# Denominators behind the fourth value tile, key tiles with a bias last, first maximum pair behind the first score tile

### What is the reference?

```python
x = x + xattn(ctx, mask, layernorm(x))     # 16 heads of 64
#   keys and values from concat(layernorm(ctx), lat): 154 + 512 rows
#   sim = (q * SCALE) @ k.T; sim -= max(sim); masked context rows -> -inf
#   softmax over the 666 keys, @ v, @ Wo
x = x + ffn(layernorm(x))                  # 16 experts of 64, 4 groups, top 2 groups, top 4 experts
#   h = silu(x @ w1) * (x @ w3), weighted sum of h @ w2, plus one shared expert
```

### What does the change do?

The key tiles are numbered anew: the four without bias come first, then the two with a bias. The row maxima's first pair is issued behind the first score tile, no longer ahead of it. The first group of value tiles has four tiles, so the denominators are issued behind the fourth tile and ahead of the last two. The split call of `next_max` issues the same products in the same order. The order of the key tiles is that of the exponentials, of the sum and of the values too.

```diff
-KEY_AT = [0] + [RW + P * t for t in range(KT - 1)]
+KEY_AT = [RW + P * t for t in range(1, KT - 1)] + [RW, 0]
...
             act.wait_ge(st_done, u * STU + n + 1)
-            bias = {0: dict(bias=kbias[:, 1, b:b + 1]), 1: dict(bias=kbias[:, 0, b:b + 1])}.get(n, {})
+            bias = {0: dict(bias=kbias[:, 1, b:b + 1]), RW: dict(bias=kbias[:, 0, b:b + 1])}.get(KEY_AT[n], {})
...
-        FIRST_J, LAST_J = range(KT - 1), range(KT - 1, KT)
+        FIRST_J, LAST_J = range(KT - 2), range(KT - 2, KT)
...
-            max_scores(u + 1, other, 0)
-
             pe.wait_ge(k_lo, u + 2)
             pe.wait_ge(rows_out, u + 1)
             score_tile(u, par, 0)
+            max_scores(u + 1, other, 0)
...
-            next_max(u + 1, other, (2, 3))
+            next_max(u + 1, other, (2,))
+            next_max(u + 1, other, (3,))
             score_tile(u, par, 3)
```

### What did one profiled run look like?

One profiled execution on the slowest core, in us unless ns is written; L12 is line 12 of the kernel. 1 busy time (PEld: TensorE's weight loads), 2 busy tenths in 40 slices (PEclk: granted clock), 3 DMA queues, 4 the chain that ended last, 5 costly groups with the idle time before them and its releaser, 6 DMA issues.

```text
span 370.2 us, 5741 instructions
## 1 busy us (share of the span) xinstructions
PE 347.7 (94%) x2105; PEld 210.6 (57%) x2105; DVE 257.5 (70%) x440; ACT 177.5 (48%) x224; POOL 214.0 (58%) x126
## 2 busy tenths in 40 slices
PE   0679999999999999999999999999999999989996
PEld 0257474747474747474747474747474645456562
DVE  5897885848484848484848484848484856478664
ACT  2158472727272727272727272727272566138230
POOL 3356979876767667676767575858584842500000
PEclk9999999999999999999999999999999999999999
DMA  6610000000000000100000000000000000420062
GB/s 142 211 35 16 7 16 14 18 28 2 28 2 28 2 28 2 28 2 28 2 28 2 28 3 28 4 26 7 9 7 9 7 2 9 160 70 2 4 196 90
DMA packets 13696, 12.32 MB, mean 33 GB/s; under 512 B 2260, under 2 KB 10952, under 8 KB 13672
## 3 DMA queue, kind: packets, MB, share of 16 engines
q1 hardware_dynamic: 13384, 11.92, 10.6%
q10 hardware_dynamic: 288, 0.07, 0.1%
HBM read 11.39 MB, written 0.59 MB: 32 GB/s over the span
## 4 chain that ended last, share of the span: by engine, by line
PE 85%; DVE 6%; ACT 6%; issue 1%; DMA 1%; POOL 1%; DVEq 0%
PE psS L979 22%; PE psX L989 21%; PE psX L953 6%; PE psS L946 5%; ACT PR L419 5%; PE psX L999 4%; PE psX L1018 4%; PE psS L923 3%; PE psX L910 2%; PE psS L928 2%; PE psX L912 2%; PE psX L911 2%; PE psX L967 2%; PE psS L989 1%; PE psS L930 1%; PE psS L929 1%
## 5 line engine op out<-in xcount | busy, mean ns | idle before, releaser
L353 POOL TENSOR_TENSOR SUM<-SUM,PR 128x1024 f32<-128x1024 f32 x62 | 147.2, 2374 | 5.8
L649 DVE TENSOR_REDUCE nm<-psX 128x2 f32<-128x672 f32 x128 | 104.6, 853 | 15.7 <-PE psX L953 14.5
L348 POOL TENSOR_TENSOR SUM<-PR 128x1024 f32<-128x1024 f32 x16 | 38.4, 2397 | 83.4 <-ACT PR L419 71.2
L989 PE MATMUL psX<-PR,V 128*64 128x512 f32 x360 | 83.2, 596 | 0.0
L419 ACT ACTIVATE PR<-psS,kbias 128x1024 f32<-128x1024 f32 x32 | 34.0, 1113 | 93.0 <-PE psS L979 92.9
L419 ACT ACTIVATE PR<-psS 128x1024 f32<-128x1024 f32 x64 | 65.5, 1027 | 12.5 <-PE psS L979 11.5
L629 DVE STREAM_TRANSPOSE dturn<-psX 128x512 f32<-128x512 f32 x15 | 10.8, 717 | 62.7 <-PE psX L999 62.7
L989 PEld LDWEIGHTS psX<-PR,V 128*64 128x64 f32 x360 | 24.6, 137 | 45.2 <-issue 45.2
L953 PE MATMUL psX<-KH,QH 64*128 64x336 f32 x256 | 40.9, 354 | 2.6 <-DVE nm L649 1.1
L979 PE MATMUL psS<-QH,KH 64*128 64x512 f32 x192 | 40.2, 414 | 2.2 <-ACT PR L419 0.2
L953 PEld LDWEIGHTS psX<-KH,QH 64*128 64x128 f32 x256 | 24.0, 184 | 27.0 <-issue 13.2
(11 more groups left out here) (183 smaller groups left out, 481.3 us busy)
## 6 DMA issues: line engine op xcount, KB each, us to landing
PR<-comb_rows SPq DMA_DIRECT2D x32, 128.0 KB, 3.0
wqk<-in_wqkv SPq DMA_DIRECT2D x16, 128.0 KB, 2.1
wv<-in_wqkv SPq DMA_DIRECT2D x16, 64.0 KB, 1.7
wop<-in_wo SPq DMA_DIRECT2D x16, 64.0 KB, 1.8
w1s<-in_w SPq DMA_DIRECT2D x1, 544.0 KB, 6.1
w3s<-in_w SPq DMA_DIRECT2D x1, 544.0 KB, 7.8
x_tok<-in_xt SPq DMA_DIRECT2D x2, 256.0 KB, 3.5
acc<-in_xT SPq DMA_DIRECT2D x1, 512.0 KB, 8.4
```

The costliest lines, as they stand in the source:

```text
L348: nc.gpsimd.tensor_tensor(s[:, :, :], pr[:, 0], pr[:, 1], ALU.add).then_inc(sum_step if tiles > 2 else sum_done, 1)
L353: nc.gpsimd.tensor_tensor(s[:, :, :], s[:, :, :], pr[:, t], ALU.add)\
L649: nc.vector.tensor_reduce(nm2[:, n // 2, n % 2, :], psX[n % 2][:, :].rearrange("p (h n) -> p h n", h=2)[:, :, 0:HALF], AX.X, ALU.max, nega ...
L989: last = nc.tensor.matmul(value_bank(u)[cols, :], V[par][:, j, cols], PR[par][:, j, h, :], start=j == 0, stop=j == KT - 1)
```

### How fast was the old version?

| | |
|---|---|
| time, median of 3 | 372.02 us (371.96 to 373.08) |
| the profiled execution: its time / its span | 371.98 us / 370.2 us |
| TensorE busy | 347.7 us, 94% |
| VectorE busy | 257.5 us, 70% |
| GpSimd busy | 214.0 us, 58% |
| ScalarE busy | 177.5 us, 48% |
| exponential with bias (mean of 32) | 1113 ns |
| exponential without bias (mean of 64) | 1027 ns |
| chain that ended last, by engine | PE 85%, DVE 6%, ACT 6%, issue 1%, DMA 1%, POOL 1% |

### What did the forecast say?

TensorE was taken as the bound at 18.3 us a unit, the change closing a loop through GpSimd's sum of 18.34 us. 372.0 + 0.5 (13 units) + 0.8 (last unit) = 373.3 us, range 371.2 to 374.6.

### Faster or slower?

Change in run time: +1.3%.

The changed kernel took 377.58 us (median of 4 runs, 377.46 to 377.67) against 371.99 us before (median of 4, 371.94 to 373.08): a ratio of 1.013, 95% interval 1.0111 to 1.015. It is slower by 5.6 us, outside the predicted range.

A forecast was written before the change was run, and what follows sets the result against it.

The forecast's parts named there:

- the sum of losses: Whole kernel: 372.0 us before, plus some 0.5 over 13 units and 0.8 in the last, gives 373.3 us.
- TensorE is the bound before the change: Attention stage: one unit takes 18.3 us, with TensorE's matmuls following each other almost without a gap.
- The gap behind the first maximum pair closes, the second exponential ends 0.26 us earlier: Score tiles: 0.35 us of maximum pair leaves the chain, two exponentials lose some 0.1 us each; about 0.26 us earlier.
- The denominators meet the sum: a loop of 18.34 us against 18.30: Denominators, moved 0.86 us earlier, meet GpSimd's sum: 5.77 + 0.24 refill + 12.29 + 0.04 signal, together 18.34 us.
- All units alike: Attention units: some 0.5 us lost over 13 units; only the last charged separately, some 0.8 us for one value tile.
- The later maximum pair comes before VectorE has normalised: VectorE, start of a unit: the later maximum pair should still come before it has finished normalising; no size given.
- Strongest way out: no refill, short wait, 370.2 us: Wait for GpSimd's sum: unit 18.1 us, 13 units give back 2.6, last takes 0.8; 370.2 us; chance of faster 0.17.

The follow-up runs named there:

- the kernel with the shorter sum: The whole change, with GpSimd adding five exponential tiles instead of six in the first 15 units: 368.78 us, ratio 0.9889.
- the second profile of the same kernel: Profile from running the whole change once more, unaltered, beside the kernel before on one chip: 377.61 us against 371.84, ratio 1.0133.

### Why was the prediction wrong?

It had the direction and the mechanism, but not the size: 1.3 us forecast, 5.6 us measured, about 4.4 of it due to the change. The step that failed is the sum of losses: 0.04 us a unit was charged where 0.20 was lost, and the longer steps into the second and the last unit were not charged at all. The main cause is GpSimd's sum. The denominators, issued one value tile earlier, always wait for it, and the loop from the sum over the denominators, two value tiles and two score tiles back to the exponential that starts the next sum takes 18.49 us a unit, where TensorE alone needs 18.04 and the kernel before took 18.29. With the denominators put back and the rest of the change kept the kernel took 369.24 us; with nothing but the denominators moved, 378.81 us; with the whole change and one addition less on GpSimd in each unit, 368.78 us, while the same addition less left the kernel before at 371.58 us and its unit at 18.29.

- **"TensorE is the bound before the change": right.** The shorter sum left the unit of the kernel before at 18.29 us.
- **"The gap behind the first maximum pair closes, the second exponential ends 0.26 us earlier": right as a mechanism, the size was too large.** From the denominators to the end of the second exponential the kernel with the denominators moved alone takes 6.24 us on average, with the whole change 6.07: 0.17 us, not 0.26. The maximum pair's 0.26 us is saved, but the first score matmul behind the value tiles then takes the 0.11 us by which its own pair lags (0.34 us to the next pair of products, where 0.23 is usual), which the maximum pair had borne. The missing bias gives the two exponentials 0.02 us together (2.12 to 2.10), not 0.2: without the bias the second waits for its score tile.
- **"The denominators meet the sum: a loop of 18.34 us against 18.30": this is the step that failed in size.** The loop measured 18.48 in the unit read and 18.49 on average. From the exponential to the denominators it is 12.41 us and not 12.33: the step from the last addition to TensorE takes 0.15 us, where 0.04 had been taken from a wait for ScalarE. To the second exponential it is 6.07 us and not 6.01, and that this half came so near is luck, as three of its terms were off and nearly cancel. It began at 5.17 us, since the start of the denominators was read from the chain of waits (154.45); their first product starts at 154.28 in TensorE's timeline, so the way was 5.33 us on average, and the sum was ready 0.66 us ahead of its use and not 0.8. The gain was 0.17 us and not 0.26. And TensorE needs only 0.05 us more behind the wait, not 0.24: with the whole change and the shorter sum, where nothing waits, this way is 6.02 us. The missing 0.14 us are small beside either half, but they are the whole difference of two loops that nearly tie: 0.2 us a unit instead of 0.04, 2.5 us over twelve units where 0.5 was forecast for thirteen.
- **"All units alike": wrong at both ends.** From the first to the second denominators 0.42 us was lost: before the change the sum ended only 0.4 us ahead of its use there (62.49 against 62.88). GpSimd's five additions take 12.5 us in the first two units and 12.4 in the sum that the last unit waits for, since they lie 0.14 us apart, where it is 0.08 in the twelve between, whose sum takes 12.2; why is not shown. Into the last unit, which has no key or query projection, the denominators had started 0.14 us behind the sum already. The prediction said that they couldn't move up and charged one value tile behind them (0.8, measured 0.85). It overlooked that the value tile behind the previous unit's denominators lengthens the way into that last sum as well: another 0.75 us.
- **"The later maximum pair comes before VectorE has normalised": it didn't.** VectorE idles 0.52 us ahead of its first maxima. That costs nothing: the whole change with the shorter sum idles alike (0.51 us) and is some 3.8 us faster than the kernel before, group by group.
- **"Strongest way out: no refill, short wait, 370.2 us":** the loop was longer than the sum of its rows instead of shorter. The other 1.2 us of the 5.6 was not foreseen and is not the change's: either kernel takes one of two times, some 1.5 us apart, for a stretch near the start in which TensorE runs slower. All four first runs of the changed kernel were at the upper one, three of four of the kernel before at the lower.

How near TensorE's own work would have come can be read too. In the kernel with the shorter sum the denominators start 3.48 us behind the first of the four value tiles (129.73 to 133.21), in the changed kernel 3.88 us. So TensorE loses 0.40 us there, though the trace credits the wait with only 0.21 us; the rest probably hides in the modelled ends of the last matmuls. A stall is better taken from starts than from the idle time in the row.

The Trainium skill (Perfetto Trace Analysis, "Identifying the Most-Contended Engine" and "Optimization Strategy") goes by the engine with the highest occupancy (for TensorE it judges the headroom by MFU, the achieved share of peak arithmetic, and by the weight loads' share) and by the gaps on it. The trace agrees as to the place: the gap in front of the denominators, repeated in each unit, named GpSimd. But the engine that closed the loop was only 57% busy, while TensorE's matmuls went from 94% to 93% and its weight loads from 57% to 56%. The same skill (GPSIMD Engine Reference, "Elementwise — side-by-side cycle accounting") states 4497 ns for GpSimd's float32 addition of 2048 elements and 2293 ns for VectorE's. Here 1024 elements per partition took 2372 ns on GpSimd, half of the 4497 and a little more, so the trace agrees; the same addition on VectorE wasn't run here.

### What carries over to other kernels?

Before you issue a consumer earlier, take its slack in the new place: the sum was ready 0.66 us ahead of its use, while the move asked for 0.86 us and the rest of the change for another 0.25. Work issued behind a blocked instruction waits with it, so a tile moved behind the wait joins the loop that feeds the wait: count the whole loop, the first and last rounds by themselves. When two loops tie to within 1%, take each signal from a row of the same two engines (here 0.15 us from GpSimd's addition to TensorE, 0.04 from ScalarE to TensorE, 0.08 from ScalarE to GpSimd) and each start from one and the same view, and put the parts of a change that touch different limits to the test one by one: here two parts together gain 0.25 us a unit and the third turns that into a loss of 0.20.

### What did the runs show of the hardware?

TensorE ran a stretch of about 3 us near the start at little more than half its pace in some executions and not in others, of the same kernel. In the first profile of the changed kernel the stretch lay at 25 to 28.4 us and the granted clock was 0.51 there, which is the 1.2 GHz level against 2.4. This is the view of the stretches 18.6 to 22.2 and 24.9 to 28.4 us (us, busy times of PE, PEld, DVE, ACT and POOL, granted clock, DMA share, GB/s):

```profile
18.60:22.20 3.60, 3.21 (x23) 2.61 (x24) 3.45 (x6) 2.70 (x5) 2.91 (x3) 1.00 0.14 36
24.90:28.40 3.50, 3.32 (x12) 2.56 (x13) 2.93 (x6) 0.60 (x1) 0.00 (x0) 0.51 0.00 0
```

In the second profile of the same kernel the slow stretch lay at 18.7 to 22.4 us, and the record shows a clock of 1.00:

```profile
18.60:22.20 3.60, 3.51 (x16) 3.17 (x16) 2.49 (x4) 2.69 (x5) 2.92 (x3) 1.00 0.11 36
24.90:28.40 3.50, 2.38 (x15) 1.48 (x14) 3.40 (x6) 1.13 (x2) 0.00 (x0) 1.00 0.00 0
```

Twelve small matmuls took 2.93 us there instead of 1.60, a factor of 1.8. What TensorE did before was the same in both: it was idle for most of the time (7.46 us busy in the first 20). But in the profiled execution of the kernel before, which has no such stretch, it was 7.45 us, so this doesn't tell which execution gets one; the cause stays open. That the second stretch too was at the lower clock is an inference from the factor and not shown by the record. The matmuls' own durations tell such a stretch in either case, and GpSimd's first sum starts 1.6 us later.
